# Reordering the head of a four-batch attention and mixture-of-experts kernel: values kept in PSUM, filler matmuls early, the second batch's front end behind the gate

## The chip, the cores and the metric

The kernel runs on one core of a Trainium2 chip. The metric is device time in microseconds (us). Before the change three runs gave 395.92 us as their median (394.83 to 396.49).

## What is computed

One transformer block over 4 batches of 1,024 tokens with width 128, all in float32. Below, `attn` and `ffn` are the two halves, cut to what matters:

```python
# attn(x): x normalised, T = 1024, D = 128
q, k, v = x @ Wq + bq, x @ Wk + bk, x @ Wv + bv
scores = where(causal, q @ k.T / sqrt(128), -1e30)
e = exp(scores - max over the whole TxT matrix)
w = e / (sum over the whole TxT matrix)          # one maximum and one sum per batch
return w @ v
# ffn(x): 8 experts of inner width 176, top 2 by softmax, and a shared expert of 352
logits = x @ gate_w.T ; s = softmax(logits) ; weights = top-2 of s, divided by their sum
return sum_e weights[e] * ((silu(x @ wg[e]) * (x @ wu[e])) @ wd[e]) + silu(x @ swg) * (x @ swu) @ swd
# block
x = x + layernorm(attn(layernorm(x)))
x = x + layernorm(ffn(layernorm(x)))
```

## The kernel before

**Tiling.** A batch is 8 tiles of 128 tokens, in two halves of 512 columns (h = 0, 1). The experts' inner width is 14 chunks of 128 (3 of the shared expert first, the last of them 96 rows, then 11 routed), so a batch's feed-forward is 28 steps k: a gate projection into one of three PSUM banks GB, an up projection into one of two banks UB, SiLU on ScalarE, the products on VectorE, and a down projection into bank DB. Each float32 product of 512 columns is made of three passes of a split (`split3`: upper by upper, upper by lower, lower by upper), so nearly every operand has an upper part cast by ScalarE (`_h`) and a lower part subtracted by VectorE or GpSimd (`_l`).

**Order.** Nothing schedules: the five engines each run a list written out by hand, tied by counting semaphores. `body(b)` interleaves the attention of batch b with the feed-forward of batch b-1, so from batch 1 on TensorE has matmuls to put under every latency. The first batch's attention has nothing under it. It is the **head**: the lines after the helpers in each engine's function, up to `body(1, True)`. Its chain is:

- load x, the first norm's statistics (`ln1_variance`, VectorE), the power -1/2 on GpSimd (`pow_ln1`), the normalised rows on ScalarE (`ln1`), transposes (`yT`), `keys` (the product of Wq and Wk is formed first, so that the keys take one projection), `scores` in 12 units u; for each unit the row maximum (`shift`, VectorE) and `exps` (ScalarE).
- the maximum over everything: `max_row`, `max_all` on TensorE with a VectorE reduction after each, then `factor` (ScalarE), which writes `fac`. `scale_values` multiplies the values V by `fac` into VP. `sums` gives the sum zp, `sum_all` spreads it and `epsilon` makes `ez` of it (VectorE).
- `attend(0, 0)` and `attend(0, 1)` multiply E by VP. The second waits for `ez`, since it overwrites the bank that the sum is read from. Then per half `o_squares`, `pow_attention` (GpSimd), `x1`, `x_squares`, `pow_ln2` (GpSimd), `ln2`, the transposes `y2T`, and for the whole batch `gate`, `logits`, `pick_experts` and `expert_weights` (VectorE), which write `wn`.
- `weightsT` transposes `wn`, VectorE copies it to wT, and SyncE stores it to DRAM and loads it back spread over the partitions (`spread`), as WS. The routed products (`weigh`) need WS.

In the kernel before, the second batch's whole front end (`ln1_variance(1, ...)`, `ln1(1, ...)`, `yT(1, ...)`, `keys(1, ...)`, `values(1, ...)`) is threaded into this head, ahead of the gate, and `projections(0, 0)` and `(0, 1)` too. The splits of the weights run on GpSimd beside it (`lower_gate_up`, `split_down`, with the means taken out by `centre_down` on VectorE). `fill(n)` issues n matmuls whose result nobody reads. The down weights lie in the same memory as WS, so no WS load is issued before `wd_split`.

## Time and profile before

| | before |
|---|---|
| median of 3 runs | 395.92 us |
| profiled execution | 393.82 us |
| its span, first to last instruction | 392.0 us |
| mean granted TensorE clock | 0.987 |
| busy: TensorE, VectorE, ScalarE, GpSimd | 91%, 66%, 66%, 56% |
| head, up to the first scores of batch 1 (timeline) | 75.25 us |

The span is what the timeline covers; some 2 us of the profiled execution's time lie outside it. A row of a timeline gives the start and the length of an instruction (or of several alike, xN), and in brackets the idle time of its engine before it and what ended that.
### The profile page before, as it was taken

To read this page: it belongs to the slowest core of one execution; us is meant where nothing else is said; L and a number is where in the kernel's file an instruction comes from. 1 tells how busy PE (TensorE), PEld (TensorE's weight loads), DVE (VectorE), ACT (ScalarE), POOL (GpSimd) and SP (SyncE) were. 2 spreads that over 40 slices of the span, in tenths; PEclk is the share of its full clock that TensorE was granted. 3 is DMA by queue.
4 is the path that set the end of the run, shared out by engine and by line. 5 is a ranking of instruction groups with operands and counts; after the bars stand their busy time and mean duration, and the time that the engine had idled before them with its cause. 6 is when DMAs were issued, how large, how long until landed. Compare 5 with 4: busy or idle time off the path is not lost.

```text
span 392.0 us, 5819 instructions
## 1 busy us (share of the span) xinstructions
PE 356.9 (91%) x1800; PEld 284.9 (73%) x1800; DVE 259.6 (66%) x595; ACT 256.9 (66%) x651; POOL 217.9 (56%) x247
## 2 busy tenths in 40 slices
PE   2887886999999999999999999999999999999992
PEld 2566763768877878768867868767878877887881
DVE  4678566655676794855676894946637884584761
ACT  4764754756698956656699856656697756555651
POOL 4865862512678665312679665411678475666662
PEclk9998998999999999999999999999999999999998
DMA  6910001940210006530220006530220008551000
GB/s 201 263 56 1 1 0 45 254 135 23 69 72 0 2 28 204 131 99 15 78 71 3 27 28 168 154 102 12 80 81 0 28 28 225 177 180 39 28 0 27
DMA packets 27182, 30.74 MB, mean 78 GB/s; under 512 B 3048, under 2 KB 15824, under 8 KB 27152
## 3 DMA queue, kind: packets, MB, share of 16 engines
q1 hardware_dynamic: 26576, 30.24, 26.7%
q8 instruction: 14, 0.23, 0.3%
q10 hardware_dynamic: 576, 0.13, 0.2%
q14 instruction: 16, 0.13, 0.1%
HBM read 28.14 MB, written 2.23 MB: 77 GB/s over the span
## 4 chain that ended last, share of the span: by engine, by line
PE 65%; ACT 13%; DVE 11%; issue 5%; POOL 4%; POOLq 0%; DVEq 0%; ACTq 0%
PE SC L621 8%; PE UB L299 5%; PE GB L299 5%; PE UB L300 5%; PE UB L301 5%; PE GB L301 5%; PE GB L300 5%; PE DB L697 5%; PE DB L700 5%; PE DB L698 4%; ACT OT L851 3%; ACT E L910 3%; PE SC L588 2%; ACT Y L875 2%; PE SC L639 2%
## 5 line engine op out<-in xcount | busy, mean ns | idle before, releaser
L470 POOL TENSOR_TENSOR H_l<-work,H_h 128x512 fp32r<-128x512 f32 (+1 forms) x112 | 144.5, 1292 | 132.2 <-ACT H_h L935 114.3
L935 ACT ACTIVATE H_h<-work 128x512 fp32r<-128x512 f32 (+1 forms) x112 | 70.3, 628 | 19.9 <-DVE work L1282 16.1
L1269 DVE TENSOR_TENSOR work<-UB,WS 128x512 f32<-128x512 f32 x88 | 60.4, 687 | 32.1 <-PE UB L301 30.3
L941 ACT ACTIVATE GB<-GB 128x512 f32<-128x512 f32 x88 | 51.4, 588 | 30.1 <-PE GB L301 29.5
L1282 DVE TENSOR_TENSOR work<-work,GB 128x512 f32<-128x512 f32 x88 | 60.4, 687 | 7.1 <-issue 4.3
L299 PE MATMUL GB<-Y_h,Wg_h 128*128 128x512 f32 (+1 forms) x112 | 47.9, 428 | 0.9 <-DVE wT L1260 0.9
L299 PE MATMUL UB<-Y_h,Wu_h 128*128 128x512 f32 (+1 forms) x112 | 45.1, 403 | 2.5 <-DVE work L1284 1.7
L697 PE MATMUL DB<-H_h,Wd_h 128*128 128x512 f32 (+1 forms) x112 | 45.1, 403 | 0.5 <-ACT OF L949 0.5
L301 PE MATMUL GB<-Y_h,Wg_l 128*128 128x512 f32 (+1 forms) x112 | 44.8, 400 | 0.0
L700 PE MATMUL DB<-H_l,Wd_h 128*128 128x512 f32 (+1 forms) x112 | 44.2, 395 | 0.4 <-POOL H_l L470 0.4
L300 PE MATMUL GB<-Y_l,Wg_h 128*128 128x512 f32 (+1 forms) x112 | 44.5, 397 | 0.0
L300 PE MATMUL UB<-Y_l,Wu_h 128*128 128x512 f32 (+1 forms) x112 | 44.3, 396 | 0.0
L698 PE MATMUL DB<-H_h,Wd_l 128*128 128x512 f32 (+1 forms) x112 | 44.2, 395 | 0.0
L301 PE MATMUL UB<-Y_h,Wu_l 128*128 128x512 f32 (+1 forms) x112 | 44.2, 395 | 0.0
L621 PE MATMUL SC<-VP,E 128*128 128x128 f32 x288 | 35.0, 284 | 2.6 <-DVE ez L1186 2.6
L621 PEld LDWEIGHTS SC<-VP,E 128*128 128x128 f32 x288 | 34.2, 200 | 2.7 <-issue 2.7
L910 ACT ACTIVATE E<-SC,nbias 128x512 f32<-128x512 f32 (+3 forms) x40 | 23.5, 589 | 18.7 <-DVE nbias L1157 18.2
L1157 DVE TENSOR_REDUCE nbias<-SC 128x1 f32<-128x512 f32 (+3 forms) x40 | 22.6, 568 | 19.3 <-PE SC L592 10.8
L1284 DVE TENSOR_TENSOR work<-work,UB 128x512 f32<-128x512 f32 (+1 forms) x24 | 16.3, 683 | 24.3 <-PE UB L301 12.2
L299 PEld LDWEIGHTS UB<-Y_h,Wu_h 128*128 128x128 f32 (+1 forms) x112 | 20.9, 187 | 10.3 <-DVE work L1284 3.1
L697 PEld LDWEIGHTS DB<-H_h,Wd_h 128*128 128x128 f32 (+1 forms) x112 | 21.2, 189 | 6.1 <-ACT OF L949 1.4
L700 PEld LDWEIGHTS DB<-H_l,Wd_h 128*128 128x128 f32 (+1 forms) x112 | 21.0, 187 | 6.0 <-POOL H_l L470 0.8
(224 smaller groups left out, 666.9 us busy)
## 6 DMA issues: line engine op xcount, KB each, us to landing
WS<-wT_rows SPq DMA_DIRECT2D x32, 256.0 KB, 4.0
WS<-wT_rows SPq DMA_DIRECT2D x16, 224.0 KB, 4.1
WS<-wT_rows SPq DMA_DIRECT2D x16, 192.0 KB, 3.7
WS<-wT_rows SPq DMA_DIRECT2D x16, 160.0 KB, 3.9
WS<-wT_rows SPq DMA_DIRECT2D x16, 128.0 KB, 4.1
out<-X SPq DMA_DIRECT2D x8, 256.0 KB, 2.3
X<-in_L_attn_x SPq DMA_DIRECT2D x3, 512.0 KB, 5.3
WS<-wT_rows SPq DMA_DIRECT2D x16, 96.0 KB, 3.4
```

The source lines that it names most:

```text
L299: nc.tensor.matmul(out_ap, wh, xh, start=True, stop=False)
L300: nc.tensor.matmul(out_ap, wh, xl, start=False, stop=False)
L301: return nc.tensor.matmul(out_ap, wl, xh, start=False, stop=True)
L470: nc.gpsimd.tensor_tensor(H_l[0:r, q, :], H[0:r, q, :], H_h[0:r, q, :].bitcast(F32), ALU.subtract).then_inc(lo_ready, 1)
L621: last = nc.tensor.matmul(SC[1 - h][:, t * P:(t + 1) * P], E[:, at:at + P], VP[:, u, :], start=j == 0, stop=j == js[-1])
L697: nc.tensor.matmul(DB[:, :], Wd_h[0:r, w, :], H_h[0:r, q, :], start=c == 0, stop=False)
L698: nc.tensor.matmul(DB[:, :], Wd_l[0:r, w, :], H_h[0:r, q, :], start=False, stop=False)
L700: last = nc.tensor.matmul(DB[:, :], Wd_h[0:r, w, :], H_l[0:r, q, :], start=False, stop=c == NC - 1)
L935: nc.scalar.activation(H_h[0:r, k % RING, :], H[0:r, k % RING, :], ACT.Copy).then_inc(hi_ready, 1)
L941: nc.scalar.activation(GB[s % 3][:, :], GB[s % 3][:, :], ACT.Silu).then_inc(s_ready, 1)
L1269: v.tensor_tensor(TU[:, s % 2, :], UB[s % 2][:, :], WS[:, w, :], ALU.mult).then_inc(u_used, 1)
L1282: v.tensor_tensor(H[:, s % RING, :], TU[:, s % 2, :], GB[s % 3][:, :], ALU.mult).then_inc(h_ready, 1)
```

## The change

- **Values stay in PSUM.** For batch 0 the bias of the values is put into the bank by a one-row matmul ahead (`bias`), the values are added to it, and `scale_values` reads PSUM. The two VectorE evictions in the middle of the maxima are gone; `values` itself moves behind the last scores and between the small matmuls of the maximum, where the fillers were.
- **Early work of TensorE.** `warm(n)` puts 128-column matmuls of the identity ahead of and between the preparations of the weights' product, whose transposes wait for two of the four small loads instead of all. The upper part of that product and the key row are cast by ScalarE; the second half of the first norm is normalised by VectorE.
- **The first batch's chain comes first.** VectorE does `epsilon(0)` ahead of the second batch's statistics, some of which are put into waits of the maximum; ScalarE casts `Wu_h` after the sixth `exps` and not before the first; GpSimd takes 6 of the 7 pieces of `Wu_l` after the sum; both halves of `y2T` and the gate come ahead of the projections.
- **Behind the gate.** Of the second batch, `yT`, `keys` of the first half stay ahead; `values(1, 0)`, `yT(1, 1)` and `keys(1, 1)` come after the gate's weights, `values(1, 1)` in step 3 of `body(1)`. The key terms of batch 1, a product on GpSimd and a sum on VectorE, become eight one-column float32 matmuls (`key_columns`). Three steps of projections stand in the head, not two.
- **All batches.** `weightsT` is one transpose of 32 columns per half (tokens' tiles and experts together), not four of 8; the copy of wT is 32x128, not 8x512. `max_row` waits for the last unit that uses its bank, not for all `exps`. The down weights move to WS slots 7 to 10, so that the first seven slots can be loaded before `wd_split`.

VectorE from the factor on (VP the scaled values, rf and zp the sum, st_x to ve_x the second batch's statistics, zs and ez the sum's epsilon). Before, `ez` stands behind the statistics; the first rows and the last are:

```order
L1179 TENSOR_TENSOR VP<-V,fac 128x512
L1173 TENSOR_TENSOR rf<-rsum,fac 128x12
L1174 TENSOR_REDUCE zp<-rf 128x1
L1179 TENSOR_TENSOR VP<-V,fac 128x1024
L1115 MEMSET scratch 128x1
L1120 BN_STATS st_x<-X 128x6 x4
```

and, 15 rows on,

```order
L1129 TENSOR_SCALAR nmu_r<-sum_x 128x4
L1130 TENSOR_SCALAR ve_x<-ve_x 128x4
L1185 COPY zs<-SC0 128x1
L1186 TENSOR_SCALAR ez<-zs 128x1
L1100 TENSOR_REDUCE wmean<-WS 128x6
L1101 TENSOR_SCALAR wmean<-wmean 128x6
```

In the change `ez` follows the scaled values, which are read from the banks GB2 and DB:

```order
L1311 TENSOR_TENSOR VP<-GB2,fac 128x512
L1301 TENSOR_TENSOR rf<-rsum,fac 128x12
L1302 TENSOR_REDUCE zp<-rf 128x1
L1311 TENSOR_TENSOR VP<-GB2,fac 128x512
L1311 TENSOR_TENSOR VP<-DB,fac 128x512
L1321 COPY zs<-SC0 128x1
L1322 TENSOR_SCALAR ez<-zs 128x1
L1226 BN_STATS st_x<-X 128x6
L1237 TENSOR_TENSOR dif_x<-st_x 128x4
L1238 TENSOR_TENSOR sum_x<-st_x 128x4
```

The statistics of the second batch's rows (19 rows before, from the memset on) moved from ahead of `ez` to behind it, but for three that stand between the steps of the maximum.

TensorE from the gate's logits (into SC0 before) to the weights' transposes, before the change; what comes next is step 2 of the projections:

```order
L639 MATMUL SC0<-gwT_s,work 128x8 x8
L299 MATMUL GB1<-Y2_h,Wg_h 128x512
L300 MATMUL GB1<-Y2_l,Wg_h 128x512
L301 MATMUL GB1<-Y2_h,Wg_l 128x512
L299 MATMUL UB1<-Y2_h,Wu_h 128x512
L300 MATMUL UB1<-Y2_l,Wu_h 128x512
L301 MATMUL UB1<-Y2_h,Wu_l 128x512
L652 MATMUL DB<-ident,wn 8x128 x4
L652 MATMUL GB2<-ident,wn 8x128 x4
L299 MATMUL GB2<-Y2_h,Wg_h 96x512
```

With the change, from the last projection ahead of the weights on (V holds the second batch's normalised rows, DB the transposed weights):

```order
L324 MATMUL GB2<-Y2_h,Wg_l 96x512
L723 MATMUL DB<-ident,wn 32x128
L620 MATMUL SC1<-Wv_s,YF 128x128 x4
L578 MATMUL SC0<-ident,V 128x128 x4
L322 MATMUL UB0<-Y2_h,Wu_h 96x512
L323 MATMUL UB0<-Y2_l,Wu_h 96x512
L324 MATMUL UB0<-Y2_h,Wu_l 96x512
L723 MATMUL DB<-ident,wn 32x128
L322 MATMUL SC0<-YT_h,A_h 128x512
L323 MATMUL SC0<-YT_l,A_h 128x512
L324 MATMUL SC0<-YT_h,A_l 128x512
L322 MATMUL GB0<-Y2_h,Wg_h 128x512
```

The values, a set of transposes and the keys of the second batch now stand between the weights and step 3 (GB0), which before followed at once.

ScalarE at the same place with the change (before, the rows there were the table load, two SiLU outputs and then only the casts to H_h in turn with SiLU):

```order
L1021 ACTIVATE eg<-lg 128x64
L1038 ACT_TABLE_LOAD
L1038 ACTIVATE work<-GB0 128x512
L948 ACTIVATE V<-X,off_x,rs_x 128x128 x4
L1038 ACTIVATE work<-GB1 128x512
L980 ACTIVATE YT_h<-SC0 128x512
L1028 ACTIVATE H_h<-work 128x512
L985 ACTIVATE YF<-SC0 128x512
L1038 ACTIVATE work<-GB2 96x512
L1028 ACTIVATE H_h<-work 128x512
L989 ACTIVATE KK_h<-SC0,wqbk 128x512
L1034 ACTIVATE GB0<-GB0 128x512
```

`silu(0, 2)` and `upper(0, 1)` stand behind the copy YF, which waits for VectorE's lower part.

The diff, cut to what the prediction speaks of:

```diff
-DOWN_CUT = 6
+DOWN_CUT, DOWN_SLOT, UP_FIRST = 8, 7, 1
+HEAD_STEPS = 3
...
-        Wd_s = WS[:, :, :].rearrange("p c t -> p (c t)")[:, 0:NC * P].rearrange("p (c h) -> p c h", h=P)
+        Wd_s = WS[:, :, :].rearrange("p c t -> p (c t)")[:, DOWN_SLOT * HALF:DOWN_SLOT * HALF + NC * P].rearrange(
+            "p (c h) -> p c h", h=P)
...
                 sp.wait_ge(wT_ready, n + 1)
-                sp.dma_start(wT_rows[f, g], wT[:, g * HALF:(g + 1) * HALF]).then_inc(wT_stored, 16)
+                sp.dma_start(wT_rows[f, g].rearrange("e (t p) -> (e t) p", p=P), wT[:, g, :]).then_inc(wT_stored, 16)
                 sp.wait_ge(wT_stored, 16 * (n + 1))
                 for c in range(NR):
+                    if n == 0 and c == DOWN_SLOT:
+                        sp.wait_ge(wd_split, 1)
                     if n > 0:
                         sp.wait_ge(u_used, (n - 1) * NR + c + 1)
...
+            lower_gate_up(Wu_l, Wu_s, Wu_h, parts(FF)[:UP_FIRST])
+            pool.wait_ge(zp_ready, 1)
+            lower_gate_up(Wu_l, Wu_s, Wu_h, parts(FF)[UP_FIRST:]).then_inc(wgu_split, 1)
...
+            pow_attention(0, 0)
             pow_ln1(1, 0)
             pow_ln1(1, 1)
-            pow_attention(0, 0)
-            key_products(1, 0)
-            key_products(1, 1)
+            pow_attention(0, 1)
             pow_ln2(0, 0)
...
+            def bias(h):
+                if h == 0:
...
+                nc.tensor.matmul(value_bank(0, h)[:, :], ones[0:1, :], bv_b[0:1, None, :].to_broadcast([1, TPH, P]),
+                                 start=True, stop=False)
+
+            def values(b, h, tiles=range(TPH)):
...
+            def key_columns(b):
+                for t in range(NT):
+                    last = nc.tensor.matmul(front_bank(b, 0, "columns")[:, t:t + 1], YF[:, t * P:(t + 1) * P], wkbq[:, :],
...
-                pe.wait_ge(exps_done, NU * (b + 1))
+                n = max(u for u in range(NU) if u % score_banks(b) == 0) + 1
+                pe.wait_ge(exps_done, NU * b + n)
...
-                for t in range(TPH):
-                    last = nc.tensor.transpose(gate_bank(b, h)[0:NE, t * P:(t + 1) * P], wn[:, h * TPH + t, :], ident[:, :])
-                last.then_inc(wT_ps, 1)
+                nc.tensor.transpose(gate_bank(b, h)[0:NE * TPH, 0:P], wn[:, h, :, :].rearrange("p e t -> p (e t)"), ident[:, :]
+                                    ).then_inc(wT_ps, 1)
...
+                    if k == HEAD_STEPS and first:
+                        values(b, 1)
+                        key_columns(b)
...
             yT(0, 0)
+            warm(1)
...
             keys(0, 1)
+            bias(0)
             pe.wait_ge(identb_ready, 1)
-            pe.wait_ge(values_centred, 1)
-            for u in range(NU):
+            scores(0, 0, alone=True)
+            bias(1)
+            for u in range(1, NU):
                 scores(0, u, alone=True)
-                if u == 5:
-                    values(0, 0, alone=True)
-                if u == 7:
-                    values(0, 1, alone=True)
+            values(0, 0)
             max_row(0)
-            pe.wait_ge(wgu_split, 1)
-            fill(2)
+            values(0, 1, range(2))
             max_all(0)
-            fill(5)
+            values(0, 1, range(2, TPH))
             sum_all(0)
             attend(0, 0)
             attend(0, 1)
+            pe.wait_ge(wgu_split, 1)
+            fill(8)
             yT(1, 0)
-            yT(1, 1)
-            fill(6)
+            fill(8)
             y2T(0, 0)
             keys(1, 0)
-            values(1, 0)
-            keys(1, 1)
-            values(1, 1)
+            fill(2)
+            y2T(0, 1)
+            gate(0, alone=True)
             pe.wait_ge(wgu_split, 2)
             projections(0, 0)
-            y2T(0, 1)
-            fill(4)
-            gate(0, alone=True)
             projections(0, 1)
+            gate_projection(0, 2)
             weightsT(0, 0, alone=True)
+            values(1, 0)
+            yT(1, 1)
+            up_projection(0, 2)
             weightsT(0, 1, alone=True)
+            keys(1, 1)
             body(1, True)
...
-            nc.scalar.activation(Wu_h[:, :], Wu_s[:, :], ACT.Copy).then_inc(wu_upper, 1)
             for u in range(NU):
                 exps(0, u)
+                if u == 5:
+                    act.wait_ge(wu_loaded, 32)
+                    nc.scalar.activation(Wu_h[:, :], Wu_s[:, :], ACT.Copy).then_inc(wu_upper, 1)
             factor(0)
             o_squares(0, 0)
-            act.wait_ge(wgu_split, 2)
-            ln1(1, 0)
-            ln1(1, 1)
             x_squares(0, 0)
             o_squares(0, 1)
+            ln1(1, 0)
+            yT_upper(1, 0)
+            x_squares(0, 1)
             ln2(0, 0)
-            yT(1, 0)
-            x_squares(0, 1)
-            yT(1, 1)
-            y2T(0, 0)
+            yT_whole(1, 0)
             ln2(0, 1)
+            y2T_whole(0, 0)
+            y2T_whole(0, 1)
+            y2T_upper(0, 0)
+            y2T_upper(0, 1)
...
             for u in range(NU):
                 shift(0, u)
-                if u == 5:
-                    values(0, 0, alone=True)
-                if u == 7:
-                    values(0, 1, alone=True)
             maximum(0)
             scale_values(0, 0)
             sums(0)
             scale_values(0, 1)
-            ln1_variance(1, 0)
-            ln1_variance(1, 1)
             epsilon(0)
+            ln1_stats(1, 3, TPH)
+            ln1_rest(1, 0)
+            ln1_stats(1, TPH, NT)
+            x1(0, 0)
+            ln1_rest(1, 1)
             centre_down(0)
-            x1(0, 0)
-            centre_down(1)
             x1(0, 1)
             yT(1, 0)
-            yT(1, 1)
+            centre_down(1)
             y2T(0, 0)
-            values(1, 0)
-            keys(1, 0)
-            values(1, 1)
-            key_terms(1)
-            y2T(0, 1)
-            keys(1, 1)
             logits(0)
             dve.wait_ge(ramp_ready, 1)
             pick_experts(0)
             expert_weights(0)
+            keys(1, 0)
             weightsT(0, 0)
+            y2T(0, 1)
+            product(0, 0)
             weightsT(0, 1)
-            product(0, 0)
             product(0, 1)
+            values(1, 0)
+            yT(1, 1)
+            product(0, 2)
+            keys(1, 1)
             body(1, True)
```

## Rows read from the trace of the kernel before

**Rows 1.** Windows, us: busy us (PE, PEld, DVE, ACT, POOL), PEclk, DMA share, GB/s.

```profile
37.00:38.00 1.00, 1.00 (x8) 1.00 (x8) 0.69 (x1) 1.00 (x4) 0.99 (x1) 0.57 0.00 0
40.00:41.00 1.00, 1.00 (x8) 1.00 (x8) 0.96 (x2) 1.00 (x7) 1.00 (x1) 0.72 0.00 0
...
67.00:68.00 1.00, 1.00 (x4) 0.80 (x3) 0.44 (x1) 0.39 (x1) 0.74 (x2) 0.57 0.52 164
75.00:392.00 317.00, 302.03 (x1510) 241.15 (x1508) 210.06 (x448) 212.75 (x534) 173.51 (x165) 0.99 0.26 74
```

**Rows 2.** Timeline, TensorE: start us, us, line, out<-in, xN [idle before <-what ended it].

```profile
15.53 0.63 PE L301 MATMUL SC<-YT_h,A_l 128*128 128x512 f32 x1
16.60 0.50 PE L588 MATMUL SC<-YT_h,KK_h 128*128 128x512 f32 x1 [0.44 <-DVE KK_l L1140]
...
23.04 1.05 PE L563 MATMUL DB<-Wv_s,YF 128*128 128x128 f32 x8
...
30.70 2.48 PE L621 MATMUL SC<-VP,E 128*128 128x128 f32 x20
35.73 7.67 PE L621 MATMUL SC<-VP,E 128*128 128x128 f32 x52 [2.55 <-DVE ez L1186]
...
56.30 1.92 PE L639 MATMUL SC<-gwT_s,work 128*128 128x8 f32 x16
...
62.67 0.60 PE L652 MATMUL DB<-ident,wn 128*8 128x128 f32 x4 [2.95 <-DVE wn L1255]
...
68.50 0.39 PE L300 MATMUL UB<-Y_l,Wu_h 128*128 128x512 f32 x1
68.73 0.40 PE L301 MATMUL UB<-Y_h,Wu_l 128*128 128x512 f32 x1
...
75.25 0.40 PE L588 MATMUL SC<-YT_h,KK_h 128*128 128x512 f32 x1
```

**Rows 3.** Timeline, VectorE, the head.

```profile
21.85 0.69 DVE L1146 TENSOR_TENSOR V<-GB,bv_b 128x512 f32<-128x512 f32 x1 [0.20 <-PE GB L563]
...
30.24 0.17 DVE L1174 TENSOR_REDUCE zp<-rf 128x1 f32<-128x12 f32 x1
30.32 1.21 DVE L1179 TENSOR_TENSOR VP<-V,fac 128x1024 f32<-128x1024 f32 x1
...
35.37 0.21 DVE L1186 TENSOR_SCALAR ez<-zs 128x1 f32<-128x1 f32 x1
...
46.22 1.13 DVE L1193 SCALAR_TENSOR_TENSOR X<-SC,rs,X 128x128 f32<-128x128 f32 x4 [3.17 <-POOL rs L387]
...
58.27 0.22 DVE L1207 TENSOR_REDUCE gmax<-SC 128x8 f32<-128x64 f32 x1 [0.24 <-PE SC L639]
...
62.40 0.22 DVE L1255 TENSOR_TENSOR wn<-wsel,grec 128x64 f32<-128x64 f32 x1
...
69.43 0.69 DVE L1269 TENSOR_TENSOR work<-UB,WS 128x512 f32<-128x512 f32 x1 [1.19 <-DMA WS<-wT_rows]
```

**Rows 4.** Timeline, ScalarE, the head.

```profile
16.79 1.66 ACT L1026 ACTIVATE Wu_h<-work 128x1760 fp32r<-128x1760 f32 x1
18.41 0.69 ACT L910 ACTIVATE E<-SC,nbias 128x512 f32<-128x512 f32 x1
...
27.31 0.37 ACT L910 ACTIVATE E<-UB,nbias 128x128 f32<-128x128 f32 x1
...
29.09 0.30 ACT L916 ACTIVATE fac<-val,nmg 128x12 f32<-128x12 f32 x1 [1.32 <-DVE nmg L1169]
...
51.06 1.65 ACT L875 ACTIVATE Y<-X,off,rs 128x128 f32<-128x128 f32 x4
```

**Rows 5.** Waits of ScalarE from 18 to 28.5 us: total us, times, longest.

```profile
ACT E L910 <- DVE nbias L1157: 2.0, 3, 0.9
```

**Rows 6.** Timeline, TensorE, where the weights of a later batch are transposed.

```profile
144.84 0.60 PE L652 MATMUL SC<-ident,wn 128*8 128x128 f32 x4
145.19 0.48 PE L299 MATMUL GB<-Y_h,Wg_h 128*128 128x512 f32 x1
```

298 lines of the change are left out of this document (203 added, 95 removed).

## The prediction

> **What bounds the kernel now.** I looked first at TensorE's busy time in the windows: from 75 us to the end it works 302 of 317 us [rows 1], and some 7 us of what is missing is the tail of the last batch. There is no latency left there to hide; time falls only with TensorE's own work. The other 75 us are the head, and its end is the start of the second batch's scores, at 75.25 [rows 2]. A microsecond that the head gives up is one off the whole, as long as the matmuls it had done ahead need not be caught up later. So I read the head engine by engine in the timelines, with the bracket of each row telling which wait ended last.
>
> Three places cost. (1) TensorE stands 2.55 us before the second `attend`, for `ez` [rows 2]. The sum zp is there at 30.24+0.17, but `ez` comes at 35.37: VectorE did the second batch's statistics first [rows 3]. (2) TensorE stands 2.95 us for the expert weights `wn` (62.40+0.22) [rows 2, 3]. (3) Behind each of these stalls the granted clock is half: it falls inside 37 to 38 (0.57, so near 37.1) and rises inside 40 to 41 (0.72, so near 40.6), and the second time it rises inside 67 to 68 [rows 1]. A stretch of 3.4 us at half clock costs about 1.7 us of work. The first began about 4 us after its stall did. At full clock passes of 512 columns start 0.23 us apart (68.50, 68.73) [rows 2].
>
> **The change part by part.** All times are on the timeline of before.
>
> *Up to the factor.* `fac` waits for all twelve `exps`, as ScalarE takes them in order. Before, they run from 18.41, right behind `Wu_h` (16.79, 1.66 us), to 27.68, with 2.0 us of waits: 7.3 us of work [rows 4, 5]. With the change the scores of the first unit start earlier. Removed ahead of them are one of two ScalarE copies per half (about 0.6 us) and about 0.65 us of waiting for the second half's rows; added is one bias matmul of 512 float32 columns, which I price as the values' eight records of the same columns, 1.05 us with its tail, 0.89 by starts [rows 2]. With passes of 0.23 us instead of 0.43 in between, I get scores at about 14.3 against 16.60, and the first `exps` at 16.0. The bounds are 16.0 and 17.3, the second if the early matmuls do not raise the clock. `Wu_h` now stands in the middle of the twelve: 16.0 + 7.3 + 1.7 + 0.8 of waits = 25.8, `fac` at 26.1 against 29.09+0.30 [rows 4]. Two evictions of values (0.69 each, 21.85 is one) leave VectorE [rows 3]; they are worth nothing by themselves, for ScalarE sets this end. TensorE finishes the values by 24.5 and then has nothing until zp at 27.2. That is a stall of 2.7 us where the fillers once stood, so I charge one stretch at half clock, 1.7 us.
>
> *Factor to the end of attention.* VP of the first half, rf and zp come 1.1 us behind `fac` as before: 27.2. `ez` follows after two reads of PSUM (0.6 by starts each) and two small steps: 28.9, before the second `attend` needs it. The stall (1) is gone. The 36 tiles take 72 records: the first 20 took 2.48 us [rows 2], so 8.1 us in all at full clock, plus the 1.7: from 27.4 to 37.2, against 43.40. **Gain here 6.2 us.**
>
> *A rule against this step.* The scaling row of 1,024 columns from SBUF takes 1.21 us, the eviction of 512 from PSUM 0.69 [rows 3]: by column they cost the same, and three bank reads (3 x 0.69 = 2.1 us) replace two evictions and the scalings (2 x 0.69, 0.69 and 1.21: 3.3 us). The Trainium skill, VectorE: DVE Perf Modes, "Rules for kernel authors", would have a matmul's output that is used often copied to SBUF first. By that rule the old order would be the better one; by the rows the new one saves 1.2 us of VectorE. The sum goes by the rows, and neither is on the path.
>
> *Attention to the gate's weights.* The second `x1` started 2.8 us behind `attend` (46.22) [rows 3]; now 40.0, done at 41.1. ScalarE then works without a gap: squares 1.6, `ln2` of the first half 1.6, the copy YF 0.5, `ln2` of the second half 1.65 (51.06 before) [rows 4], to 46.9. Before, gmax followed this `ln2` by 5.6 us (58.27) [rows 3], over transposes held up by a projection, four fillers and the gate's 1.92 us [rows 2]. Now transposes 0.6, one copy 0.6, the gate 1.9: gmax at 50.1. From gmax to `wn` nothing is changed: 4.35 us. `wn` at 54.5 against 62.6. **Gain here 8.1 us**, which is the whole point of the order, and the peak of it. `Wu_l` on GpSimd must be split by the first up projection at 51 and is by 31.5; the down weights wait for `wn` on purpose, take about 3.6 us and are needed at 67. Both are costed at nothing; the cover is 9 us or more.
>
> *Behind the weights, where it is given back.* Before, `wn` to scores is 12.6 us. Now TensorE waits 0.8 us for the keys' lower part, then values 0.9, transposes 0.45, an up projection 0.7, one transpose of weights: 3.1 us after `wn` it stands before the second half's keys. Ahead of these VectorE must do eight steps of 0.3 to 0.7 us, one of which waits for the second weights' transpose, to 5.5 us after `wn`; and ScalarE the copy YF, to 6.1. **A new stall of 3.0 us**, with `silu(0, 2)` and a cast to H_h queued behind that copy, and step 3 behind the keys on TensorE. Then keys 0.7, step 3 1.4, a wait of 0.4 (the keys' lower part again), values 0.9, the eight `key_columns` 1.8 (priced as the gate's sixteen records, 1.92 [rows 2]; no row shows one-column moves of this kind, so 0.5 to 1.9), steps 4 to 6 4.2, three downs 2.1: scores 17.6 us behind `wn`. The stall is as long as (2), so half clock follows for 3.4 us, 1.5 us lost: 19.1. Scores at 54.5 + 19.1 = 73.6 against 75.25: **1.65 us left of the 8.1**. WS reached VectorE at 69.43, at most 6.8 us behind `wn` [rows 3]; now 61.3, and the first up product that needs it is ready at 62.7: no wait, slack 1.4.
>
> *All batches.* Four transposes of weights stretch TensorE's line by 0.44 us (0.35 to the next start, and 0.09 more on that one [rows 6]); one takes 0.11. Six of them behind the head: 6 x 0.33 = 2.0 us, all on the bound engine. `max_row` starts perhaps 0.1 us earlier three times; I take 0.2.
>
> **Sum.** 1.65 + 2.0 + 0.2 = 3.85 us off the profiled execution of 393.82 us (span 392.0): 390.0. The median of the runs stands 2.1 above it, 395.92: **392.0 us**.
>
> **The rivals.**
>
> *A: the stalls do not halve the clock.* Stalls of 2.55 and 2.95 us did; mine are 2.7 and 3.0, just as long, but each hangs on steps that I laid by hand, and a few tenths may decide. Without both stretches 3.2 us more go: 388.8. The Trainium skill, TensorE: Matmul & The Clock Gate, "The HAM clock gate", says that the array's slow start varies from run to run; by that a second execution could fall on either side.
>
> *B: the early matmuls do not raise the clock, the change failing in what it says.* Before, the last pass of the keys (15.53) still took 0.63 us, where a pass at full clock takes 0.40 [rows 2], though matmuls had run for some 5 us. Then the first `exps` start at 17.3 and everything comes 1.5 us later: 393.5.
>
> *C: the head keeps its old length.* ScalarE has 9 us without a gap between the second `x1` and the gate, and any late input there moves `wn` one for one. With `wn` at 57.5 only 0.9 us is left: 395.0.
>
> *D: slower.* Place: TensorE from `wn` to the scores. Its work there comes in pieces between waits, so the clock may stay at half beyond one stretch. The 13.6 us of work would cost 12.1 us more than forecast, 404.1 at worst. It turns the sign from 3.9 us of extra loss, and is slower by over 0.5% from 5.9. For it: the keys at 15.53 ran slow behind work in pieces [rows 2]. Against: the clock was back [rows 1] after one stretch while work went on.
>
> **How the numbers follow.** Forecast 0.50 (390.2 to 394.0 by the bounds above: `key_columns` 1.3 less, or `wn` 2 later), A 0.20, B 0.14, C 0.09, D 0.07. The range reaches from a little below A to beyond C: 388.2 to 396.0. About 0.5% (2 us) is what a measurement here can tell. Faster than 393.9: nearly all of the forecast, A, two thirds of B: 0.77. Within: the rest of them and most of C: 0.16. Slower: D: 0.07.
>
> **What would show it.** In the profile after: no wait of `attend` for `ez`; the last `attend` over near 37; `wn` near 54.5; a TensorE wait of about 3 us before a key projection, ended by ScalarE's YF; PEclk 0.5 for some 3.4 us near 30 and near 63; scores of batch 1 near 73.6; from there to the end 2 us less than before. It is wrong if `wn` comes after 57, if the stall before the keys is under 1.5 us or over 5, or if batches 1 to 3 do not get shorter.

## The result

| | before | after |
|---|---|---|
| median of the runs taken side by side | 394.69 us (16 runs, 392.94 to 396.49) | 392.39 us (16 runs, 389.10 to 396.45) |
| ratio of after to before, 95% interval | | 0.992 (0.990 to 0.9945) |
| profiled execution, its span | 393.82, 392.0 us | 394.2, 392.4 us |
| mean granted TensorE clock there | 0.987 | 0.970 |

The change takes 0.8% off, 3.1 us by the ratio (2.2 to 4.0). The forecast was 392.0 us and a gain of 3.85. The ratios here leave out executions over 1.5% above the fastest of their kernel (two after, at 395.6 and 396.5 us, and two of `ez` put back late); the medians of all 16 are 2.3 us apart. The profile after is of an execution from the slow end of a wide spread, so it can't be set against the one before as it stands. The times follow the clock: the three executions at 0.987 took 389.1 to 389.4 us, the three at 0.970 and 0.971 took 392.8 to 394.2, the two under 0.966 took 395.6 and 396.5. In the 69 executions of the kernel before that were timed beside the experiments below, the clock lay between 0.979 and 0.987 and the time between 393.6 and 396.9, and there the one didn't follow the other: at 0.987 stand both 393.58 and 396.85.

**Profile after.** Windows of the changed kernel (columns as in [rows 1]):

```profile
10.00:11.00 1.00, 0.53 (x4) 0.34 (x3) 1.00 (x7) 0.60 (x1) 0.14 (x1) 0.85 1.16 328
14.00:15.00 1.00, 1.00 (x4) 0.48 (x3) 0.90 (x2) 0.90 (x3) 1.00 (x4) 0.95 1.13 287
17.00:18.00 1.00, 1.00 (x3) 0.33 (x2) 0.37 (x1) 0.59 (x2) 1.00 (x3) 0.76 1.00 265
24.00:25.00 1.00, 1.00 (x5) 0.79 (x5) 0.53 (x2) 0.78 (x3) 0.00 (x0) 0.82 0.00 0
65.00:66.00 1.00, 1.00 (x5) 0.77 (x4) 0.68 (x1) 0.79 (x2) 0.39 (x1) 0.66 0.94 197
68.00:69.00 1.00, 1.00 (x7) 1.00 (x6) 0.73 (x2) 0.07 (x1) 0.79 (x1) 0.64 1.04 223
77.00:392.00 315.00, 300.22 (x1493) 239.76 (x1491) 207.73 (x446) 213.25 (x534) 173.43 (x165) 1.00 0.25 71
```

Each pair of rows ahead of the last is the two edges of a stretch at half clock: 10.7 to 14.1, 17.5 to 24.4 and 65.3 to 68.7. The edges are worked out as in the prediction: a slice of 1 us that reads 0.76 was at half clock for its last 0.48 us. In the same way two more were found, 48.2 to 51.7 and 55.1 to 58.5. That is some 20 us in the head against two stretches of 3.4 us before [rows 1]. The last row answers to the last of [rows 1].

TensorE, timeline (answers to [rows 2]; L610 is the bias matmul, L688 `attend`, L723 the transpose of the weights, L629 `key_columns`):

```profile
9.42 0.66 PE L578 MATMUL SC<-ident,Y 128*128 128x128 f32 x4 [0.66 <-ACT Y L948]
...
10.77 1.11 PE L578 MATMUL SC<-ident,Y 128*128 128x128 f32 x4 [0.47 <-DVE Y L1191]
...
14.55 1.12 PE L610 MATMUL GB<-bv_b,ones 1*128 1x512 f32 x2
15.60 0.50 PE L654 MATMUL SC<-YT_h,KK_h 128*128 128x512 f32 x1
...
31.39 0.38 PE L675 MATMUL SC<-zp,ones 128*128 128x1 f32 x2 [0.95 <-DVE zp L1302]
31.63 8.28 PE L688 MATMUL SC<-VP,E 128*128 128x128 f32 x72
...
64.61 0.47 PE L322 MATMUL SC<-YT_h,A_h 128*128 128x512 f32 x1 [2.88 <-ACT YF L985]
...
69.23 1.84 PE L629 MATMUL SC<-wkbq,YF 128*128 128x1 f32 x16
...
77.32 0.40 PE L654 MATMUL SC<-YT_h,KK_h 128*128 128x512 f32 x1
```

`attend` is one row of 72 records without a wait: stall (1) is gone, and 8.28 us is near what was forecast (8.1). The bias costs what was charged (1.05 us by starts, 14.55 to 15.60). The new stall before the second half's keys is there, 2.88 us and ended by YF. `key_columns` takes 1.84 us. But four transposes that take 0.66 us at 9.42 take 1.11 at 10.77, where the clock has gone, the first scores come at 15.60 and not at 14.3, and the second batch's scores start at 77.32, 2.1 us *later* than before.

VectorE (answers to [rows 3]):

```profile
30.36 0.69 DVE L1311 TENSOR_TENSOR VP<-GB,fac 128x512 f32<-128x512 f32 x1 [0.18 <-ACT fac L1001]
...
31.17 0.17 DVE L1302 TENSOR_REDUCE zp<-rf 128x1 f32<-128x12 f32 x1
...
32.63 0.21 DVE L1322 TENSOR_SCALAR ez<-zs 128x1 f32<-128x1 f32 x1
...
33.48 0.77 DVE L1238 TENSOR_TENSOR sum_x<-st_x 128x4 f32<-128x4 f32 x1
34.17 0.77 DVE L1239 TENSOR_TENSOR vs_x<-st_x 128x4 f32<-128x4 f32 x1
...
43.08 1.12 DVE L1329 SCALAR_TENSOR_TENSOR X<-SC,rs,X 128x128 f32<-128x128 f32 x4 [1.32 <-POOL rs L411]
...
53.93 0.22 DVE L1343 TENSOR_REDUCE gmax<-DB 128x8 f32<-128x64 f32 x1 [0.83 <-PE DB L709]
...
58.06 0.28 DVE L1392 TENSOR_TENSOR wn<-wsel,grec 128x64 f32<-128x64 f32 x1
```

ScalarE (answers to [rows 4]; L995 are the `exps`, L1001 is `fac`):

```profile
17.41 0.69 ACT L995 ACTIVATE E<-SC,nbias 128x512 f32<-128x512 f32 x1 [1.99 <-DVE nbias L1279]
...
19.76 0.58 ACT L995 ACTIVATE E<-SC,nbias 128x384 f32<-128x384 f32 x1 [1.57 <-DVE nbias L1279]
...
30.02 0.31 ACT L1001 ACTIVATE fac<-val,nmg 128x12 f32<-128x12 f32 x1
```

`ez` comes 2.6 us behind `fac`, not 6.3. From `fac` on the chain runs as laid out: `fac` is 3.9 us behind its forecast of 26.1, and `wn` (58.06 + 0.28) is 3.8 behind its own of 54.5. All the lateness arises ahead of `fac`: the first `exps` start at 17.41, not 16.0, since the keys ran at half clock, and the other 2.5 us are lost between the twelve, whose scores (17.67 to 27.4) ran mostly at half clock.

### The profile page after: what moved, and what is told of

Its sections match the earlier page's. It is cut to its first block, busy times and chain, and to the rows that moved or that the text cites. A ratio compares the mean times of both kernels' runs of the same rounds, so it can differ in the third digit from the quotient of the medians.

```text
span 392.4 us, 5878 instructions
## 1 busy us (share of the span) xinstructions
PE 366.4 (93%) x1823; PEld 292.9 (75%) x1823; DVE 256.7 (65%) x594; ACT 256.4 (65%) x649; POOL 215.1 (55%) x245
## 4 chain that ended last, share of the span: by engine, by line
PE 68%; ACT 13%; DVE 9%; issue 4%; POOL 3%; DMA 1%; POOLq 0%; DVEq 0%; ACTq 0%
PE SC L688 8%; PE UB L322 5%; PE UB L323 5%; PE UB L324 5%; PE GB L322 5%; PE GB L324 5%; PE GB L323 5%; PE DB L763 5%; PE DB L766 5%; PE DB L764 4%; ACT OT L924 4%; ACT E L995 3%; PE SC L654 2%; PE SC L578 2%; DVE nbias L1279 2%
## 5 line engine op out<-in xcount | busy, mean ns | idle before, releaser
L995 ACT ACTIVATE E<-SC,nbias 128x512 f32<-128x512 f32 (+3 forms) x40 | 23.5, 590 | 21.3 <-DVE nbias L1279 20.9
L688 PE MATMUL SC<-VP,E 128*128 128x128 f32 x288 | 33.1, 276 | 0.0
L688 PEld LDWEIGHTS SC<-VP,E 128*128 128x128 f32 x288 | 32.5, 192 | 0.0
L1421 DVE TENSOR_TENSOR work<-work,UB 128x512 f32<-128x512 f32 (+1 forms) x24 | 16.4, 682 | 24.0 <-ACT work L1038 13.3
```

Of the source, the lines that this page charges most:

```text
L688: last = nc.tensor.matmul(SC[1 - h][:, t * P:(t + 1) * P], E[:, at:at + P], VP[:, u, :], start=j == 0, stop=j == js[-1])
```

## The experiments

Two questions stood open: which part of the change the gain comes from, and whether the late head is the order's fault or the clock's. Every kernel was timed in five rounds; the kernel before, measured beside them, had medians of 394.3 to 394.6 us.

### One transpose alone

On the kernel before, only the weights' transpose (with its copy and store) is changed:

```diff
-                for t in range(TPH):
-                    last = nc.tensor.transpose(gate_bank(b, h)[0:NE, t * P:(t + 1) * P], wn[:, h * TPH + t, :], ident[:, :])
-                last.then_inc(wT_ps, 1)
+                nc.tensor.transpose(gate_bank(b, h)[0:NE * TPH, 0:P], wn[:, h, :, :].rearrange("p e t -> p (e t)"), ident[:, :]
+                                    ).then_inc(wT_ps, 1)
```

> The kernel before with one part of the change alone: one transpose of 32 columns per half for the expert weights, the layout of wn and wT that goes with it, and the smaller copy. My theory: the six transposes behind the head lie on TensorE, the bound engine, so batches 1 to 3 get 2.0 us shorter (6 x 0.33), and in the head the chain from wn to the next projection another 0.7 us: 2.5 us off, ratio to before about 0.994. The rival (the shorter stretch behind the scores of batch 1 in the changed kernel, 315.1 us against 316.8, comes from something else): no difference, ratio 0.999 to 1.001.

Measured: 390.95 us median (390.22 to 394.11, 9 runs), ratio 0.992 (0.989 to 0.995). That is as much as the whole change. The theory's 0.994 lies in the interval and the rival's 0.999 does not. TensorE's timeline and windows of this run:

```profile
74.24 0.40 PE L588 MATMUL SC<-YT_h,KK_h 128*128 128x512 f32 x1
```

```profile
75.00:389.00 314.00, 299.11 (x1488) 239.08 (x1487) 206.71 (x447) 212.05 (x533) 173.05 (x165) 0.99 0.27 75
```

`wn` is done at 62.61, as before; the scores start 1.0 us earlier; from there to the end it takes 315.0 us (span 389.2) against 316.8 before. So the simplest line of the change carries all of the gain that the median shows (390.95 against the change's 392.39, with overlapping intervals), and the reordered head, in the median, adds none.

### Four transposes: the order without it

The changed kernel with the same edit undone.

> The changed kernel with only the single transpose of weights undone: four transposes of 8 columns per half again, and the copy and the store of 8x512. Theory (the single transpose is worth 3.6 us by itself, as it was on the kernel before, and adds to the rest; the new order of the head alone is no gain): from the last scores' start of batch 1 to the end 1.7 to 1.8 us longer, the head 1 us longer, median 395.5 to 396.5, at or above the kernel before (ratio 1.002 to 1.005). Rival (the two parts overlap, since both shorten what stands behind the weights, and the order brings its own gain): 393.5 to 394.5, the ratio at or under 1.0.

Measured: 393.27 us (391.69 to 396.60, 12 runs), ratio 0.9987 (0.996 to 1.0014). The theory's 1.002 to 1.005 lies outside the interval; the rival's "at or under 1.0" lies in it, and the median is 0.2 us under the rival's. So by itself the head's order makes no difference that the interval can tell. Its profiled execution (clock 0.986) has only two stretches at half clock, 49.5 to 52.9 and 63.2 to 66.6, and none ahead of `fac`, and so shows the order itself: `fac` 26.29, `ez` 28.92, `attend` over at 36.2, gmax 49.61, `wn` done at 53.96. Beside it the forecasts: 26.1, 28.9, 37.2, 50.1, 54.5. Behind `wn`:

```profile
61.76 0.47 PE L322 MATMUL SC<-YT_h,A_h 128*128 128x512 f32 x1 [3.29 <-ACT YF L986]
...
74.48 0.40 PE L654 MATMUL SC<-YT_h,KK_h 128*128 128x512 f32 x1
```

The chain gains 8.7 us on the one before, and of these 0.8 are left at the scores (74.48 against 75.25). From there to the end it is 316.8 us, as before: that part is the transposes' alone.

### `ez` put back late

The changed kernel, VectorE's `epsilon(0)` behind the second batch's statistics again:

```diff
-            epsilon(0)
             ln1_stats(1, 3, TPH)
             ln1_rest(1, 0)
             ln1_stats(1, TPH, NT)
-            x1(0, 0)
             ln1_rest(1, 1)
+            epsilon(0)
+            x1(0, 0)
```

> The changed kernel with one step put back: ez behind all of the second batch's statistics, as before. My theory: ez comes 3.2 us later, near 35.9 in place of 32.6; TensorE waits some 2 us before the second attend, and that wait goes through to wn and to the scores of batch 1, so 2 us more than the changed kernel (about 394.4), with at times another 1.7 us for a stretch at half clock behind it. The rival (the chain through the second batch's squares and the GpSimd powers hides it, as these were late anyway): within 0.5 us of the changed kernel.

Measured: 397.29 us (396.18 to 403.38, 10 runs), ratio 1.006 (1.003 to 1.008): 4.9 us over the change, where 2 were expected, or 3.7 with a stretch at half clock. TensorE:

```profile
34.89 8.76 PE L688 MATMUL SC<-VP,E 128*128 128x128 f32 x52 [3.87 <-DVE ez L1322]
```

and VectorE's second `x1`:

```profile
46.46 1.13 DVE L1329 SCALAR_TENSOR_TENSOR X<-SC,rs,X 128x128 f32<-128x128 f32 x4 [6.41 <-POOL rs L411]
```

The wait is 3.87 us, longer than the 2.55 of before [rows 2], since `fac` came 2.2 us sooner (26.91) and `ez` only 0.8 (34.53). `attend` ends at 43.6, where it ended before (43.40), and the scores start at 79.99. Behind the wait two stretches at half clock came in a row, 33.8 to 40.6, where one was charged. The step is worth more than expected, *inside this order*.

### `ez` alone, on the kernel before

The kernel with the one transpose, and `epsilon(0)` moved ahead of the two `ln1_variance` of the second batch; nothing else.

> The kernel before with the single transpose of the weights (390.95 in its own run) and one step of the change more: VectorE makes ez ahead of the second batch's statistics. All else stays: values evicted, Wu_h first, the second batch's front end ahead of the gate. My theory: the wait of 2.6 us before the second attend goes and the half clock behind it too, the attends end near 39 in place of 43.3; ScalarE then does the second batch's rows first, so the second half's squares come 2 us earlier, and since no work of TensorE was moved behind the weights, all of that is kept: 1.5 to 3 us under 390.95. The rival (the step is worth nothing without the rest of the order, since the second batch's rows on ScalarE and GpSimd hold the squares up): within 0.7 us of 390.95.

Measured: 391.50 us (390.91 to 392.78, 6 runs), ratio 0.992 (0.990 to 0.995): nothing over the one transpose, though `attend` lost its wait and ended at 39.7 instead of 43.3. GpSimd says where it went (L387 is the power, rs_x the second batch's, ms_o and rs the first's):

```profile
36.35 1.02 POOL L387 TENSOR_TENSOR rs_x<-ve_x,neg_half 128x4 f32<-128x4 f32 x1 [0.55 <-DVE ve_x L1129]
...
38.37 0.30 POOL L399 TENSOR_SCALAR ms_o<-ms_o,ez 128x4 f32<-128x4 f32 x1
38.75 1.04 POOL L387 TENSOR_TENSOR rs<-ms_o,neg_half 128x4 f32<-128x4 f32 x1
```

and VectorE:

```profile
46.36 1.12 DVE L1192 SCALAR_TENSOR_TENSOR X<-SC,rs,X 128x128 f32<-128x128 f32 x4 [2.10 <-POOL rs L387]
```

The first batch's power stood behind two of the second batch on GpSimd, so the first `x1` came at 39.82, the squares behind it, and the second `x1` at 46.36 (before 46.22 [rows 3]). A step taken off one engine's queue is worth nothing until the other queues have the same order.

### The first batch first on three engines, its gate still last

The kernel of the last experiment, and on GpSimd and ScalarE the first batch's steps ahead of the second's; on VectorE the first `x1` goes ahead of the down weights' centring. TensorE keeps its list of before.

```diff
+            pow_attention(0, 0)
             pow_ln1(1, 0)
             pow_ln1(1, 1)
-            pow_attention(0, 0)
+            pow_attention(0, 1)
+            pow_ln2(0, 0)
             key_products(1, 0)
             key_products(1, 1)
-            pow_ln2(0, 0)
-            pow_attention(0, 1)
+            pow_ln2(0, 1)
...
+            x_squares(0, 0)
+            o_squares(0, 1)
             act.wait_ge(wgu_split, 2)
             ln1(1, 0)
             ln1(1, 1)
-            x_squares(0, 0)
-            o_squares(0, 1)
+            x_squares(0, 1)
             ln2(0, 0)
```

> The kernel before with the single transpose, ez ahead of the second batch's statistics, and the first batch's powers (GpSimd), sums of squares (ScalarE) and first x1 (VectorE) ahead of the second batch's, which stays ahead of the gate on TensorE, as before. Theory (ez alone gave nothing because x1 of the first half stood behind the second batch on GpSimd and the sums behind ln1 on ScalarE; freed of both, the 3.6 us that attend gains reach wn): second x1 near 43, wn at 59 to 60.5, nothing to catch up behind wn, so scores of batch 1 at 71 to 73, median 387.5 to 389.5. Rival 1 (the second batch's front end on TensorE, VectorE and ScalarE ahead of the gate takes the gain; only moving it behind the gate brings wn forward): wn at 61.5 or later, median 390.5 to 392. Rival 2 (TensorE's clock falls once more, since attend ends before the transposes have their input): wn at 60 to 61, one more stretch of half clock, 389.5 to 390.5.

Measured: 390.93 us (389.14 to 393.36, 6 runs), ratio 0.992 (0.989 to 0.995). VectorE:

```profile
42.40 1.12 DVE L1192 SCALAR_TENSOR_TENSOR X<-SC,rs,X 128x128 f32<-128x128 f32 x4
...
56.72 0.23 DVE L1206 TENSOR_REDUCE gmax<-SC 128x8 f32<-128x64 f32 x1 [0.23 <-PE SC L639]
```

and TensorE:

```profile
72.57 0.40 PE L588 MATMUL SC<-YT_h,KK_h 128*128 128x512 f32 x1
```

The second `x1` comes 3.8 us sooner, as the theory had it, but gmax only 1.55 us: 14.3 us from the one to the other, where before it was 12.05 [rows 3] and with the change 10.85. `wn` is done at 61.12, between the two rivals' figures, and the median is the first rival's. What fits it: ScalarE does the two `ln1` for the second batch (3.18 us from 39.93) and four copies ahead of the first batch's last `ln2`, and the clock was at half from 41.2 to 48. The scores of batch 1 start at 72.57, 1.7 us sooner than with the one transpose alone. But this profile is of the fastest of the six executions (389.14), and the medians are equal, so for the median that gain is not shown. With the front end behind the gate `wn` does come further forward (53.96 with four transposes); what that costs comes behind `wn`.

### The bias over 128 rows

In the changed kernel the bias matmul has one row of the array. Here it has 128 rows of 1/128 (the same number of columns and the same result).

```diff
-                nc.tensor.matmul(value_bank(0, h)[:, :], ones[0:1, :], bv_b[0:1, None, :].to_broadcast([1, TPH, P]),
+                nc.tensor.matmul(value_bank(0, h)[:, :], even[:, :], bv_b[:, None, :].to_broadcast([P, TPH, P]),
```

> The changed kernel with the two bias matmuls of the first batch's values over 128 rows in place of one (weights of 1/128, the same number of columns, the same two records each). They take the same time. One theory of the half clock at 17.2 to 24.1 us in the profile of the changed kernel: the array counts a one-row matmul as little work, so the clock falls behind them, and with full rows it stays at 2.4 GHz over the scores; the last exps ends near 27 in place of 29.9 and the whole is 2 to 3 us shorter than the changed kernel. The rival (what decides is idle time, and the idle 9.0 to 10.8 us brought it about, or chance): the same stretch at half clock, and no difference.

Measured: 390.87 us (389.00 to 392.18, 6 runs), ratio 0.989 (0.986 to 0.9925). That is 1.5 us under the change, where the theory asked for 2 to 3. In its profile the clock does not fall between 15 and 28.6, passes are 0.39 us by 15.80, and `fac` comes at 26.65 and `wn` at 56.64. But other stretches came (11.6 to 15, 28.6 to 32, 45.7 to 49.1, 52.5 to 56, 62.8 to 66.2), the clock of its six runs is 0.974 to 0.983, and the interval overlaps the change's. That one-row matmuls are why the clock falls at 17.5 it doesn't show, and the other profiles speak against them as the whole cause: four more kernels keep the one-row bias (`ez` late, keys later, more fillers, four transposes), and in none of their profiles does the clock fall between 17 and 24.

### More matmuls where TensorE stands

The changed kernel with five fillers before the sum, 12 and 16 for the two times 8, and 4 before the gate.

> The changed kernel with more fillers in the head and nothing else: 5 ahead of the sum's matmul, 12 in place of 8 behind attend, 16 in place of 8 ahead of the first half's second-norm transposes, 4 ahead of the gate. My theory now: what the new head loses against its best executions (389.1 us at a mean granted clock of 0.987) is stretches at half clock in the head, each behind waits that the fillers do not cover; with these covered the stretches near 29, 46 and 53 us go, the mean clock is 0.98 or more in nearly every execution, and the median comes to 390 or less (2 us or more under the changed kernel). The rival (the median is set by the chain of ScalarE, VectorE and GpSimd, under which the array's clock does not matter): at most one stretch less, or the same time within 0.7 us even with a higher clock.

Measured: 390.19 us (389.08 to 391.76, 6 runs), ratio 0.989 (0.986 to 0.992), clock 0.983 to 0.991. The six lie within 2.7 us, where the change's sixteen lie within 7.3; the median is 2.2 us under the change's, 0.2 short of the theory, and the intervals overlap a little. Windows and TensorE:

```profile
17.00:24.00 7.00, 7.00 (x42) 5.54 (x42) 5.51 (x11) 5.75 (x14) 4.01 (x7) 1.00 0.45 124
```

```profile
28.41 8.28 PE L688 MATMUL SC<-VP,E 128*128 128x128 f32 x72
...
48.21 1.88 PE L709 MATMUL DB<-gwT_s,work 128*128 128x8 f32 x16
...
73.19 0.40 PE L654 MATMUL SC<-YT_h,KK_h 128*128 128x512 f32 x1
```

This execution is nearly the forecast's own head: `fac` 26.78, `attend` over at 36.7, gmax at 50.12, `wn` done at 54.52, scores at 73.19 (forecast 26.1, 37.2, 50.1, 54.5, 73.6). Two stretches at half clock are left in it, 9.9 to 13.3 and 61.1 to 64.5.

### The warming matmuls taken out

The changed kernel without the 12 `warm` matmuls.

> The changed kernel without the matmuls of the identity at its start (12 fewer). The theory of the change's own words: they raise the clock for the transposes, the keys and the first scores, so without them the passes up to about 17 us take 0.63 us, the scores start 0.5 to 1 us later and the whole is 1 us or so longer. The rival: the profile of the changed kernel shows half clock from 10.8 to 14 us in spite of them, so they give nothing: within 0.5 us, and the scores of batch 0 start within 0.3 us of 15.6.

Measured: 395.12 us (391.88 to 396.91, 12 runs), ratio 0.9987 (0.995 to 1.002): 2.7 us over the change. The runs lie in two groups, five at 391.9 to 392.6 and six at 396.4 to 396.9 (one lies between), at nearly the same mean clock, 0.979 to 0.983. Its profile is of the upper group. TensorE, ScalarE and a window:

```profile
17.43 0.63 PE L652 MATMUL SC<-YT_l,KK_h 128*128 128x512 f32 x1
17.85 0.63 PE L653 MATMUL SC<-YT_h,KK_l 128*128 128x512 f32 x1
```

```profile
19.38 0.69 ACT L991 ACTIVATE E<-SC,nbias 128x512 f32<-128x512 f32 x1 [3.69 <-DVE nbias L1275]
```

```profile
12.00:26.00 14.00, 14.00 (x32) 8.16 (x33) 6.71 (x11) 5.55 (x15) 8.47 (x16) 1.00 0.60 162
```

The window reads 1.00, but starts of passes are 0.42 us apart (17.43, 17.85), which is half clock; the row at full clock is 0.23 [rows 2]. Passes stay that far apart up to 26.6. The first scores start at 16.83, 1.2 us later than with the change, the first `exps` at 19.38 and `fac` at 32.77. This is rival B's mechanism, at a far higher price than its 1.5 us: where the clock held, `fac` came at 26.3 to 26.9. So the warming matmuls do what the change says. The median moves by only 2.7 us, since five of the twelve executions lie near the change's median; how the clock went in those is not known, for only one of the upper group was profiled.

### Only the warming matmuls, on the kernel before

> The kernel before with only the matmuls of the identity added at the start (11 as soon as the identity is there, 1 and 2 more between the preparations of the weights' product, 1 between the transposes), nothing else of the change. Theory (TensorE starts at half clock, which the PEclk column does not show ahead of its first change; when it rises differs from execution to execution, and that makes the two groups of times of the kernel before, near 394.2 and near 396.1): keys of the first half at passes of 0.23 us, scores of the first unit 0.5 to 1.5 us earlier than at 16.60, the upper group gone, median 392.3 to 393.7. Rival 1 (what stands before the first scores is not on the path, since ScalarE's cast of Wu_h, done at 18.4, sets the first exps): scores earlier but fac within 0.3 us of 29.09, one group or two, median 394.0 to 394.6. Rival 2 (the clock falls again in the gaps of 0.8 us that follow, as it did with the change): half clock again near 12 to 15 and after the scores began, median 394.5 to 396.5.

Measured: 394.26 us (391.88 to 396.77, 12 runs), ratio 0.9994 (0.997 to 1.002). TensorE of its profiled execution (clock 0.974):

```profile
6.26 0.27 PE L533 MATMUL SC<-ident,Wqk_s 128*128 128x128 f32 x1
...
17.10 0.63 PE L597 MATMUL SC<-YT_l,KK_h 128*128 128x512 f32 x1
```

The transpose at 6.26 is already at full clock (0.27 us; before 0.42), and the scores at 17.10 are at half (0.63; before 0.40 from 16.94 on): the clock fell at 11.8, in the gaps of about 1 us ahead of the keys, and stayed down to 22. The second rival's mechanism holds in this execution (`fac` at 31.21, not within 0.3 us of 29.09, as the first rival asked), though the median is the first rival's. Eight of the twelve executions have a clock of 0.963 to 0.975. The other four, at 0.982 to 0.987, took 391.9 to 393.5 us, less than any of the kernel before in the same rounds (393.6). That fits the theory where the clock does not fall again; with so few it is not settled. In the median warming by itself gives nothing, and in the profiled execution what it brings is lost behind the gaps.

### The keys later

The changed kernel, with the second half's keys behind step 3 and the gate projection of step 4, and the second half's values behind the up projection of step 4, on all three engines:

```diff
             weightsT(0, 1, alone=True)
-            keys(1, 1)
             body(1, True)
...
                     if k == HEAD_STEPS and first:
+                        gate_projection(f, k + 1)
+                        keys(b, 1)
+                    if k == HEAD_STEPS + 1 and first:
                         values(b, 1)
                         key_columns(b)
```

> The changed kernel with the second half's keys of batch 1 behind step 3 of the projections and the gate projection of step 4 on TensorE, with VectorE's lower part of the normalised columns ahead of the values' eviction, and SiLU of step 2 ahead of the copy YF on ScalarE. My theory: the stall of 2.9 us before those keys is what gives the head's gain back; it shrinks to under 0.7 us, and the half clock behind it goes with it: 2.5 to 4 us shorter than the changed kernel, about 389. The rival (TensorE then waits as long somewhere else, for WS or for the second half's values): within 1 us of the changed kernel, with a wait of 2 us or more at the values or at the up projection of step 5.

Measured: 388.80 us (387.23 to 392.76, 6 runs), ratio 0.987 (0.982 to 0.991): 3.6 us under the change, as the theory had it, with intervals that overlap a little. TensorE:

```profile
28.03 9.91 PE L688 MATMUL SC<-VP,E 128*128 128x128 f32 x72
...
60.80 0.50 PE L322 MATMUL UB<-Y_h,Wu_h 128*128 128x512 f32 x1 [0.26 <-DVE work L1426]
...
65.33 1.16 PE L620 MATMUL SC<-Wv_s,YF 128*128 128x128 f32 x8 [0.80 <-DVE KK_l L1259]
...
72.31 0.40 PE L654 MATMUL SC<-YT_h,KK_h 128*128 128x512 f32 x1
```

The stall of 2.88 us has become waits of 0.26 and 0.80, the clock stays up behind `wn`, and from `wn` (56.42) to the scores it is 15.9 us, not 19.0. Ahead of it half clock came from 28.5 to 31.9, which the first row shows: the same 72 records take 9.91 us, not 8.28.

### All together

The keys later, the bias over 128 rows and the fillers in one kernel.

> The changed kernel with three things that each alone were or may be faster: the second half's keys behind step 3 (388.8 alone), the bias matmuls over 128 rows (390.9 alone) and the fillers of the run with more fillers. If the stall behind the weights and the half clock are separate losses, they add: about 3.6 + 1.5 from the changed kernel, and up to 1.5 more from the fillers: 386 to 387.5, mean clock 0.985 or more. If they are one loss seen three times, 388.5 to 389.

Measured: 384.94 us (384.71 to 386.58, 6 runs), ratio 0.9765 (0.974 to 0.979): 9.5 us under the kernel before and 7.5 under the change. The six lie within 1.9 us (clock up to 0.996). The profile is of the slowest of them, 386.58 us. TensorE:

```profile
55.15 0.27 PE L725 MATMUL DB<-ident,wn 128*32 128x128 f32 x1 [1.01 <-DVE wn L1403]
...
70.22 0.40 PE L656 MATMUL SC<-YT_h,KK_h 128*128 128x512 f32 x1
```

The gains add, more than was expected of them (386 to 387.5): 15.2 us from `wn` to the scores. And this is 6.0 us under the kernel before with the one transpose (390.95), so here the new order of the head pays, as it did not by itself.

## Why the prediction was right, and where it was not

The time, 392.0 against 392.39, was right in part by luck. Two errors of opposite sign stand in it: the gain was 2.3 us by the medians (3.1 by the ratio) and not 3.85, and the base was taken 1.2 us too high. By the prediction's own signs the profiled execution is a miss: it was to be wrong if `wn` comes after 57, and `wn` is done at 58.34. That execution took 394.2 us where the sum gave 390.0. Of the 4.2 us, 3.7 are in the head (scores at 77.32, not 73.6) and 0.5 behind it.

**The step that failed: "Up to the factor".** It took the clock as raised by the early matmuls ("passes of 0.23 us instead of 0.43") and charged no half clock ahead of `fac`; the one loss was a stall of 2.7 us before zp. The profile after shows the clock raised early, as meant, but fallen again at 10.7, ahead of the keys, and again from 17.5 to 24.4, among the scores. `fac` came at 30.02, not 26.1. Four kernels have the same lists up to `fac` on every engine, and two more differ in one thing:

| | half clock ahead of `fac`, behind the slow start | first `exps` | `fac` |
|---|---|---|---|
| the change | 10.7 to 14.1, 17.5 to 24.4 | 17.41 | 30.02 |
| four transposes | none | 16.55 | 26.29 |
| keys later | none | 16.65 | 26.40 |
| more fillers | 9.9 to 13.3 | 17.21 | 26.78 |
| `ez` put back late | 9.9 to 13.3 | 17.32 | 26.91 |
| bias over 128 rows | 11.6 to 15.0 | 17.28 | 26.65 |
| no warming | up to 26.6, by the passes | 19.38 | 32.77 |

So a stretch ahead of the scores costs 0.3 to 0.6 us at `fac`, and the 6.9 us among the scores some 3 us more, with nothing changed in the program up to there. What was mis-sized is thus the clock's loss: two stretches, 3.2 us of time, were charged, and five came in the profiled execution, some 20 us at half clock. The median lies about 3 us above the executions at 0.987. The stall before zp was mis-sized too: 0.95 us after, and 1.2 in the profiles with `fac` at 26.3 to 26.9 and no fillers before the sum, not 2.7. The half clock charged behind it came in two of those four (bias over 128 rows, keys later: `attend` takes 9.91 us), one had a longer wait put in (`ez` late), and it did not come with four transposes.

**The base.** I added 2.1 us for the distance of the median of three runs from the profiled execution. With 16 runs it is 0.9. Two figures of the working don't follow from their parts either: with `key_columns` at 1.3 us less the lower bound is 390.7, not 390.2, and the steps up to 46.9 add up to 46.5.

**Factor to the end of attention.** Right: `ez` 2.6 us behind `fac` (forecast 2.8), no wait, 9.9 us from `fac` to the end against 11.1. The 1.2 are most of the 1.7 charged for a stretch at half clock that did not come there. The three reads of PSUM took 0.69, 0.69 and 0.68 us (the first is the row at 30.36), as forecast. The Trainium skill, VectorE: DVE Perf Modes, "Rules for kernel authors", leaves both ways open for elementwise work on a matmul's output: read it from PSUM without a speed-up, or copy it to SBUF first where many operations will use it. Here bank GB is read twice and DB once, so that rule does not speak against the step, though the prediction read it so; no run tried the copy inside the new order.

**To the weights.** Right: 18.4 us from the end of `attend` to `wn` against 17.3; 17.8 with more fillers, where the clock held there, and with four transposes, where it did not from 49.5 to 52.9.

**Behind the weights.** Right in size and in cause: a stall of 2.88 (3.0) us ended by YF, half clock behind it from 65.3 to 68.7 (3.4), `key_columns` 1.84 (1.8), and 19.0 us from `wn` to the scores (19.1). The kernel with later keys is the test of that cause.

**All batches.** The term of 2.2 us measured 1.7 in the profile after (315.1 against 316.8), 1.8 with the transpose alone, 0 with it undone. That it would also give 1.0 us inside the old head I had not charged.

**The whole.** So the order of the head, for which the change is named, gives little in the median, where its losses come with it: without the single transpose the ratio is 0.9987. The single transpose alone gives as much as everything together. Where the clock held, the order took 8.7 us off `wn` and 0.8 off the scores; the rest was given back behind `wn`, and the keys later regained 3.1 us of it. Rival C's numbers (`wn` at 57.5, 395.0 us) are near those of the profiled execution (58.34, 394.2), but for another reason than its own: ScalarE's line was on time behind `fac`, and the clock ahead of it was not. D did not happen: behind the wait one stretch at half clock came, and the clock was back at 68.7. A's 388.8 us lies near the three fastest executions (389.1 to 389.4), but none of those was profiled, so whether A happened in them is not known.

**Open.** Why the clock falls at 17.5 in one execution and not in another with the same lists: TensorE had hardly a gap from 10.8 on. The Trainium skill, TensorE: Matmul & The Clock Gate, "The HAM clock gate", says that the slow start varies from run to run. By that alone the fall at 17.5 has no reason; and whether it makes the two groups of the kernel without warming is not shown. Open too is the kernel before's second group of times, at an equal clock. The mean clock can't decide it, since it does not count the half clock at the start (see below).

## What to carry to other kernels

Follow a gain to the end of the path before you count it. `ez` early gained 3.6 us at `attend` and none at the end, since GpSimd's queue kept its order; with the queues in order the second `x1` came 3.8 us sooner, and the median still did not move (390.93 us). With the gate's place moved too, `wn` came 8.7 us sooner and the scores 0.8. Only with the keys later, the fillers and the bias over 128 rows beside it was the order worth 6.0 us. Price a chain twice, with the clock held and with it lost: here that alone made 3 to 4 us at `fac`. And try the small edit that serves all batches by itself first: here it was the whole gain of the median.
